# Moving choices, ranks, scatters, the exponential and the mixes to other places in an attention-plus-MoE kernel

### Which function is being tuned?

```python
def _L0_xattn_ref(hidden_states, token_ids, Wg, Wu, Wd):      # Wg = Wu = Wd = ctx, 4 experts
    expert_ids = jnp.minimum(jnp.clip(token_ids, 0, 12499) // 3125, 3)
    for e in range(4):
        g = silu(einsum('bsd,fd->bsf', hidden_states, Wg[e]))
        u = einsum('bsd,fd->bsf', hidden_states, Wu[e])
        out = where((expert_ids == e)[..., None], einsum('bsf,df->bsd', g * u, Wd[e]), out)
def _L0_ffn_ref(x, gate_w, base_gate_up, base_down, expert_gate_up, expert_down):
    base_y = _silu_mul(x @ base_gate_up) @ base_down          # the shared expert
    w, idx = top_k(softmax(x @ gate_w), 2)                    # 8 experts, the best 2 of each row
    w = w / w.sum(-1, keepdims=True)
    out = sum over e of comb[:, e:e + 1] * (_silu_mul(x @ expert_gate_up[e]) @ expert_down[e])
    return out + base_y
x = x + _L0_xattn_ref(_layernorm(x), ids, ctx, ctx, ctx)      # x is (4, 256, 256): 1,024 rows
x = x + _L0_ffn_ref(_layernorm(x), ...)                       # gate_up 256 x 1024, down 512 x 256
```

### What does the change do?

GpSimd makes chunks 2 to 6 instead of 2 to 7, and starts them only after the five norms of the ctx stage that VectorE does; the high part of chunk 7 goes to ScalarE, its low part behind the scatters. Its small root operations stand at other places between the chunks. Choices, ranks and slot rows stand earlier in the programs of VectorE and TensorE. The exponential on ScalarE and the shares on VectorE move from the end of the shared stage into the routed stage. Loads of chunks 11 to 17 are spread differently over the first routed tiles. The mixes [0,1,2], [3,4,5], [6,7], [] become [0,1,2,3], [4,5], [], [6,7], where the third list is done with the second, and the fourth behind the last low part of VectorE.

```diff
--- before.py
+++ after.py
@@ -225,8 +225,8 @@
         ALL_CH = NCH * (E + 1)
         DVE_CH = 2
 
-        POOL_CH = range(2, 8)
-        PAD_CH = 12
+        POOL_CH = range(2, 7)
+        PAD_CH = 11
         SP_PADS = 4
         spare = [aT_hi[:, 0:D], aT_hi[:, D:2 * D], aT_lo[:, 0:D]]
 
@@ -351,10 +351,11 @@
                 load_x(n + 3)
                 store_y(n)
 
-            for n in range(EARLY_CH - PAD_CH - RAW):
+            for n, some in enumerate(((15, 16), (17,))):
                 step(n)
-                load_chunk(PAD_CH + RAW + n)
-            with sp.Fori(EARLY_CH - PAD_CH - RAW, RT_TILES - 3) as n:
+                for h in some:
+                    load_chunk(h)
+            with sp.Fori(2, RT_TILES - 3) as n:
                 step(n)
             for n in range(RT_TILES - 3, RT_TILES):
                 store_y(n)
@@ -446,24 +447,38 @@
                 pool.wait_ge(r_rstd, q)
                 g.tensor_tensor(shift2[:, c], less2[:, c], rstd2[:, c], ALU.mult).then_inc(r_shift, 1)
 
-            def scatter(group):
+            def scatter_rows(i):
+                for k in range(TOPK):
+                    g.indirect_dma_start(out=xs[:, :], in_=xa[:, i, :], in_offset=None,
+                                         out_offset=bass.IndirectOffsetOnAxis(ap=slots[:, i, k:k + 1].bitcast(U32), axis=0),
+                                         ).then_inc(st_rows, 16)
+
+            def both_parts(h, between=None):
+                pool.wait_ge(ld_raw[h], 16)
+                high_part(h)
+                if between is not None:
+                    root2(between)
+                low_part(h)
+
+
+            pool.wait_ge(a_xn_dve, 5)
+            both_parts(2)
+            both_parts(3)
+            root2(1)
+            both_parts(4)
+            root2(2)
+            both_parts(5, between=3)
+            root2(4)
+            both_parts(6)
+            pool.wait_ge(r_slot, 1)
+            scatter_rows(0)
+            scatter_rows(1)
+            root2(5)
+            scatter_rows(2)
+            for group in range(1, len(GROUPS)):
                 pool.wait_ge(r_slot, group + 1)
                 for i in range(*GROUPS[group]):
-                    for k in range(TOPK):
-                        g.indirect_dma_start(out=xs[:, :], in_=xa[:, i, :], in_offset=None,
-                                             out_offset=bass.IndirectOffsetOnAxis(ap=slots[:, i, k:k + 1].bitcast(U32), axis=0),
-                                             ).then_inc(st_rows, 16)
-
-            for n, h in enumerate(POOL_CH):
-                pool.wait_ge(ld_raw[h], 16)
-                high_part(h)
-                low_part(h)
-                if n >= 1:
-                    root2(n)
-            for group in range(len(GROUPS)):
-                scatter(group)
-
-            pool.wait_ge(r_share, 1)
+                    scatter_rows(i)
             pool.wait_ge(t_back, 1)
             def load_late(h):
                 pool.wait_ge(w_los, h - RAW - DVE_CH + 1)
@@ -508,7 +523,6 @@
                 g.indirect_dma_start(out=flat_out, in_=xres[:, i, :], in_offset=None,
                                      out_offset=bass.IndirectOffsetOnAxis(ap=row_no[:, NX + i:NX + i + 1].bitcast(U32), axis=0),
                                      ).then_inc(st_out, 16)
-            pool.wait_ge(st_out, 16 * NT)
 
         @block.scalar
         def _(act):
@@ -645,6 +659,7 @@
             fa_high(0)
             silu(5)
             norm2(3)
+            high_chunk(7)
             norm_high(3)
             a_high(5)
             gate(1)
@@ -652,8 +667,8 @@
             norm_high(4)
             fa_high(1)
             gate(2)
+            norm2(5)
             high_chunk(8)
-            norm2(5)
             norm_high(5)
             fa_high(2)
             gate(3)
@@ -661,14 +676,13 @@
             fa_high(3)
             gate(4)
             high_chunk(10)
-            act.wait_ge(r_gap, 1)
-            a.activation(egap[:, :], gap[:, :], ACT.Exp).then_inc(r_exp, 1)
+            fa_high(4)
             act.wait_ge(t_ends, 1)
-            for e in range(SP_PADS, E):
+            pad(act, SP_PADS)
+            pad(act, SP_PADS + 1)
+            gate(5)
+            for e in range(SP_PADS + 2, E):
                 pad(act, e)
-            fa_high(4)
-            gate(5)
-            high_chunk(11)
             fa_high(5)
             fx_high(LEAD)
             gate(6)
@@ -681,13 +695,18 @@
                 evict(t - 1, t - (T_R0 + 1), first=isinstance(t, int) and t == T_R0 + 1)
 
             WITH_CH = EARLY_CH - PAD_CH
-            CH_BY_TILE = [2, 2, 1, 1]
+            CH_BY_TILE = [2, 2, 2, 1]
             assert sum(CH_BY_TILE) == WITH_CH
             for n, count in enumerate(CH_BY_TILE):
                 routed(T_R0 + 1 + n)
                 for h in range(PAD_CH + sum(CH_BY_TILE[:n]), PAD_CH + sum(CH_BY_TILE[:n]) + count):
                     high_chunk(h)
-            with act.Fori(T_R0 + 1 + len(CH_BY_TILE), T_R1) as t:
+            EXP_AT = T_R0 + 10
+            with act.Fori(T_R0 + 1 + len(CH_BY_TILE), EXP_AT) as t:
+                routed(t)
+            act.wait_ge(r_gap, 1)
+            a.activation(egap[:, :], gap[:, :], ACT.Exp).then_inc(r_exp, 1)
+            with act.Fori(EXP_AT, T_R1) as t:
                 routed(t)
             for t in range(T_R1, T_ALL):
                 fa_high(t - 1)
@@ -937,14 +956,14 @@
             dve.wait_ge(o_shift, 1)
             dve.wait_ge(o_tabs, 2)
             extra_at = [dve.value_load(tab_t[0:1, b:b + 1], min_val=0, max_val=NT - 1) for b in range(NX)]
+            chunk_low(0)
             x_low(0)
             norm1(1)
-            chunk_low(0)
             gated(0)
             x_low(1)
-            chunk_low(1)
             norm1(3)
             a_low(0)
+            chunk_low(1)
             gated(1)
             x_low(2)
             norm1(5)
@@ -976,29 +995,29 @@
             gated(5)
             sum_logits(0)
             add_shared(0, 0)
+            choose(0)
             norm_low(3)
-            choose(0)
             a_low(5)
             sum_logits(1)
+            slot_rows(0)
             f_gated(1)
             add_y(5)
             statistics2(5)
+            norm_low(4)
             choose(1)
-            slot_rows(0)
-            norm_low(4)
             fa_low(1)
             sum_logits(2)
+            slot_rows(1)
             f_gated(2)
             add_shared(1, 1)
             choose(2)
-            slot_rows(1)
             norm_low(5)
             fa_low(2)
             sum_logits(3)
+            slot_rows(2)
             choose(3)
+            f_gated(3)
             v.tensor_tensor(gap[:, :], top8[:, :, 1], top8[:, :, 0], ALU.subtract).then_inc(r_gap, 1)
-            f_gated(3)
-            slot_rows(2)
             add_shared(2, 2)
             fa_low(3)
             slot_rows(3)
@@ -1044,12 +1063,6 @@
             v.tensor_scalar(tab_dst[:, :], t_dst[:, :], float(RT_TILES), float(P), ALU.add, ALU.mult).then_inc(t_to, 1)
             chain(v.scalar_tensor_tensor(out=shift[:, :], in0=start_f[:, :], scalar=float(P), in1=ebase[:, :],
                                          op0=ALU.mult, op1=ALU.subtract))
-            dve.wait_ge(r_exp, 1)
-            v.tensor_scalar(den[:, :], egap[:, :], 1.0, None, ALU.add).then_inc(r_den, 1)
-            dve.wait_ge(r_den, 1)
-            v.reciprocal(share[:, 0, :], den[:, :]).then_inc(r_den, 1)
-            dve.wait_ge(r_den, 2)
-            v.tensor_tensor(share[:, 1, :], share[:, 0, :], egap[:, :], ALU.mult).then_inc(r_share, 1)
             chain(v.tensor_tensor(moved[:, :, :, :].rearrange("p i k e -> p (i k) e"),
                                   hot_e[:, :, :, :].rearrange("p i k e -> p (i k) e"),
                                   shift[:, :].unsqueeze(1).to_broadcast([P, NT * TOPK, E]), ALU.mult))
@@ -1082,7 +1095,15 @@
             with dve.Fori(T_R0 + 1, SPLIT) as t:
                 tile(t)
 
-
+            dve.wait_ge(r_exp, 1)
+            v.tensor_scalar(den[:, :], egap[:, :], 1.0, None, ALU.add).then_inc(r_den, 1)
+            dve.wait_ge(r_den, 1)
+            v.reciprocal(share[:, 0, :], den[:, :]).then_inc(r_den, 1)
+            dve.wait_ge(r_den, 2)
+            v.tensor_tensor(share[:, 1, :], share[:, 0, :], egap[:, :], ALU.mult).then_inc(r_share, 1)
+
+
+            dve.wait_ge(r_share, 1)
             dve.wait_ge(st_rows, 16 * TOPK * NT)
             turned, apart = moved[:, 0, :, :].rearrange("p k e -> p (k e)")[:, 0:NT], moved[:, 1, :, :].rearrange("p k e -> p (k e)")[:, 0:NT]
             chain(v.tensor_tensor(turned, back[:, :, 0], back[:, :, 1], ALU.is_gt))
@@ -1096,7 +1117,7 @@
             with dve.Fori(SPLIT, T_R1) as t:
                 tile(t)
 
-            MIX = [[0, 1, 2], [3, 4, 5], [6, 7], []]
+            MIX = [[0, 1, 2, 3], [4, 5], [], [6, 7]]
             assert len(MIX) == TRAIL + 2 and sum(MIX, []) == list(range(NT)) and LEAD == 6
             dve.wait_ge(t_split, 3)
```

(6 more changed lines are left out.)

### What did one profiled run look like?

The page is one execution under the profiler, slowest core; times in us unless marked ns, Lnnn a source line. Parts: engine busy times, 40 slices in busy tenths (PEclk is TensorE's granted clock), DMA queues, the critical chain, the costliest instruction groups (busy, mean ns, idle before and its releaser), DMA issues.

```text
span 235.0 us, 4680 instructions
## 1 busy us (share of the span) xinstructions
PE 203.9 (87%) x1252; PEld 172.5 (73%) x1253; DVE 115.8 (49%) x311; ACT 96.5 (41%) x187; POOL 161.0 (69%) x135
## 2 busy tenths in 40 slices
PE   6985599999779996799999999999989999999330
PEld 1454498798669884587889988898878898889230
DVE  3955947867946657232334333342332442428810
ACT  2774335454523453236753344334334334343100
POOL 5387990899975763928988998999970275734530
PEclk9999979999967999999999999999999999999955
DMA  5983627022241371554766344341221154431210
GB/s 183 362 284 101 237 89 244 8 89 92 89 156 68 114 265 49 197 206 137 230 183 211 135 155 148 142 134 51 61 67 42 48 156 124 144 112 63 73 67 0
DMA packets 19515, 31.22 MB, mean 133 GB/s; under 512 B 2640, under 2 KB 14672, under 8 KB 19504
## 3 DMA queue, kind: packets, MB, share of 16 engines
q1 hardware_dynamic: 14624, 18.62, 24.3%
q0 software_dynamic: 3744, 11.41, 14.9%
q10 hardware_dynamic: 1136, 1.06, 1.5%
HBM read 22.82 MB, written 8.26 MB: 132 GB/s over the span
## 4 chain that ended last, share of the span: by engine, by line
PE 38%; POOL 31%; DVE 14%; issue 6%; ACT 3%; DMA 3%; ACTq 1%; DVEq 1%; POOLq 1%; SPq 0%
PE ps_up L1131 19%; POOL w_lo L439 14%; POOL w_hi L428 11%; PE ps_dn L1131 11%; PE ps_at L1122 3%; POOL raw L470 2%; DVE xres L1068 2%; DMA io<-rows_in 1%; DVE xa L828 1%; PE ps_xT L1122 1%; POOL io L407 1%; DMA ids<-in_itok_BxS_dram 1%; DVE aT_lo L706 1%; DVE pick L900 1%; PE ps_rt L1235 1%
## 5 line engine op out<-in xcount | busy, mean ns | idle before, releaser
L439 POOL TENSOR_TENSOR w_lo<-raw,w_hi 128x1024 fp32r<-128x1024 f32 x25 | 59.6, 2390 | 11.6 <-ACT w_hi L522 5.7
L706 DVE TENSOR_TENSOR aT_lo<-ps_at,aT_hi 128x512 fp32r<-128x512 f32 (+1 forms) x37 | 25.2, 682 | 48.0 <-ACT aT_hi L522 48.0
L1131 PE MATMUL ps_up<-w_lo,xT_hi 128*128 (+2 forms) x126 | 39.9, 398 | 3.4 <-ACT xT_hi L522 1.5
L931 DVE TENSOR_TENSOR hid<-hid,ps_up 128x512 f32<-128x512 f32 x31 | 21.3, 687 | 36.8 <-PE ps_up L1131 36.7
L1131 PE MATMUL ps_up<-w_hi,xT_lo 128*128 (+2 forms) x126 | 36.8, 373 | 0.5 <-DVE xT_lo L706 0.5
L1131 PE MATMUL ps_up<-w_hi,xT_hi 128*128 (+2 forms) x126 | 36.7, 373 | 0.0
L428 POOL TENSOR_TENSOR w_hi<-raw,zeros 128x1024 fp32r<-128x1024 f32 x15 | 35.9, 2396 | 0.8 <-issue 0.7
L1131 PE MATMUL ps_dn<-w_hi,aT_lo 128*128 (+1 forms) x146 | 26.2, 298 | 6.7 <-DVE aT_lo L706 6.7
L1131 PE MATMUL ps_dn<-w_lo,aT_hi 128*128 (+1 forms) x146 | 27.6, 307 | 1.4 <-ACT aT_hi L522 1.4
L606 ACT ACTIVATE hid<-ps_up 128x512 f32<-128x512 f32 x31 | 18.6, 598 | 23.5 <-PE ps_up L1131 23.5
L502 POOL DMA_INDIRECT raw<-rows_done,slots x16 | 15.3, 956 | 17.9 <-issue 16.0
(11 more groups left out here) (212 smaller groups left out, 282.6 us busy)
## 6 DMA issues: line engine op xcount, KB each, us to landing
raw<-_ffn_expert_gate_up_dram SPq DMA_DIRECT2D x10, 512.0 KB, 3.4
raw<-_ffn_expert_gate_up_dram POOLq DMA_DIRECT2D x6, 512.0 KB, 3.7
io<-rows_in SPq DMA_DIRECT2D x23, 128.0 KB, 2.1
rows_done<-io SPq DMA_DIRECT2D x23, 128.0 KB
raw<-n_L_ffn_expert_down_dram SPq DMA_DIRECT2D x5, 512.0 KB, 3.4
raw<-n_L_ffn_expert_down_dram POOLq DMA_DIRECT2D x3, 512.0 KB, 3.9
raw<-in_ctx_dram SPq DMA_DIRECT2D x1, 1024.0 KB, 8.3
raw<-_L_ffn_base_gate_up_dram SPq DMA_DIRECT2D x2, 512.0 KB, 9.4
```

The costliest lines, as they stand in the source:

```text
L439: g.tensor_tensor(w_lo[:, w:w + CH], raw[:, (h % RAW) * CH:(h % RAW + 1) * CH], w_hi[:, w:w + CH], ALU.subtract).then_inc(w_los, 1)
L706: v.tensor_tensor(out, src, hi, ALU.subtract).then_inc(done, 1)
L931: v.tensor_tensor(hid[:, 0:I], hid[:, 0:I], ps_up[:, I:GU], ALU.mult).then_inc(f_act, 1)
L1131: last = m(dst, lhs(k)[a], rhs(k)[b], start=(n == 0 and k == 0), stop=(n == len(parts) - 1 and k == ks - 1))
```

### How long did it take before?

| | |
|---|---|
| time, median of 3 runs | 237.27 us (237.05 to 241.19) |
| profiled execution: its own time, its span | 237.01 us, 235.0 us |
| TensorE busy | 203.9 us, 87% of the span |
| GpSimd busy | 161.0 us, 69% |
| VectorE, ScalarE busy | 115.8 us (49%), 96.5 us (41%) |
| one high or low part of a chunk on GpSimd | 2.40 us, 2.39 us |
| one high part of a chunk on ScalarE | 1.05 us |
| one scatter of 128 rows, start to next start | 1.27 us |
| last scatter ends; first up product of the routed stage | 87.35 us; 96.05 us |
| one routed tile on TensorE, steady | 4.84 us |
| table load of ScalarE, one before the exponential and one before the next silu | 1.28 us each, at 82.31 us and 86.89 us |
| the first up product with the last expert's weights | 174.88 us |
| GpSimd's last low part ends | 174.58 us |
| last indirect write to the output starts | 227.18 us |

### Did it help?

The kernel now needs 1.8% more time.

| | before | after |
|---|---|---|
| median, same chip, 4 runs each | 239.23 us (237.05 to 242.0) | 241.98 us (241.16 to 242.3) |
| ratio after to before | | 1.0176 (95% interval 1.0103 to 1.025) |
| span of the profiled execution | 235.0 us | 240.0 us |
| ScalarE busy, instructions | 96.5 us, x187 | 129.0 us, x213 |
| TensorE busy | 203.9 us | 208.7 us |

The change made the kernel slower by 1.8% (by 1.0 to 2.5% with the interval); the prediction was 227.7 us, with a range of 223.0 to 233.0 us. TensorE's clock falls to its lower level at places that differ between runs of the same kernel, so single runs scatter by several us; ratios come from runs on one chip, and causes are read from durations in the traces.

The account below looks back on a forecast made before the run. TensorE's order of work was taken to bound the kernel up to the routed stage, then TensorE and GpSimd together. Terms 3.5 + 4.5 + 1 - 1.9 + 2.5 = 9.6 us off 237.3 gave 227.7 us, range 223.0 to 233.0.

Parts of the forecast that it names:

- one pair of table loads: Routed stage: the moved exponential's table loads cost TensorE under 1 us, hidden in the new slack.
- The choices kept out of GpSimd's way: Shared stage: with one GpSimd chunk fewer, TensorE's 2.46 us wait and most of the low clock go, about 4.5 us.
- strongest way to no gain: VectorE's choices meet GpSimd's chunks again, a 2.4 us wait and low clock return, longer GpSimd stream holds last expert: 236 us.
- The ctx stage: Two norms ahead of chunk 1's low part, GpSimd's chunks held back: TensorE's 2.29 us wait and some low clock go, about 3.5 us.
- The last silu of the shared stage: Shared stage: without the exponential's table load ahead of this silu, another 1 us less.
- The prediction's own term: Routed stage: one more low part behind the scatters lengthens GpSimd's stream to the last expert by 1.9 us.
- The end: Kernel end: four mix operations move behind the awaited low part, two into the tile before; about 2.5 us less, with earlier last write.

### Why was the prediction wrong?

The forecast added up 9.6 us of gains; the profiled span grew by 5.0 us. In us, by stage, from the starts of TensorE's transposes of hidden rows (a routed tile is named by its number, 6 the first and 28 the last; the exponential now stands between 15 and 16). The last column is a kernel in which what went wrong in this stage is put right, against before; each of these kernels also has one silu behind the exponential:

| stretch | forecast | measured | put right |
|---|---|---|---|
| start to the last ctx pair (55.74 us before) | -3.5 | +0.6 | -3.0, with one low part put back |
| to the fifth shared tile (83.72 us before) | -4.5 | +0.4 | -4.4, with a GpSimd chunk held until the choice is made |
| to tile 6 | -1 | -1.7 | -1.7, nothing to put right |
| tile 6 to tile 28 | +1.9 | +10.1 | +1.9, with that silu and one chunk load a tile |
| tile 28 to the end | -2.5 | -4.3 | -4.4, nothing to put right |

So the sizes of the terms were nearly right, and what failed is what the moved operations met at their new places. No kernel with all of these together was run, so that their sum would hold is not shown; the clock differs between the traces, too, and 0.4 us of the -3.0 us lie ahead of the ctx stage. Of the 8.2 us that the stretch from tile 6 to tile 28 took over its forecast, the loop's table loads are 5.0 us, the order of the chunk loads 1.7 us, and a low clock behind a wait, which a second trace of the same program did not have, 1.4 us.

**The main cause: two table loads in every tile behind the exponential.** The prediction charged the moved exponential with one pair of table loads, under 1 us, hidden in slack. In the changed kernel the loop of routed tiles behind it holds two table loads of 1.28 us in each of 13 tiles, one ahead of a copy and one ahead of the silu. The tiles take 5.31 us on average in place of 4.85 us (5.5 us over 12 of them), and the exponential's own tile 6.88 us (2.0 us more); against that, the tile that took 1.2 us more in the kernel before, as TensorE waited for GpSimd's last weights, no longer does. That makes 6.4 us from tile 15 to tile 28, more than the whole loss of 5.0 us between the profiled spans. One silu of one column between the exponential and the loop took all 26 of these loads out; the tiles went back to 4.85 us, tile 15 to tile 28 took 5.0 us less, and the kernel took 235.8 us, 0.978 of before on the same chip (interval 0.970 to 0.985), where the change had taken 1.0176 of before on another. The remaining 1.4 us of the 6.4 us is the single pair that the prediction had in mind: it cost TensorE 1.3 us in its tile. Moving only the exponential and the shares on the kernel before made the same 6.4 us (70.6 us from tile 15 to tile 28 against 64.2 us). With the exponential put back to its old place, and the loop still split in two, no load was left in the loop, so the split is not the cause. What follows from this for how the loads are placed is inferred and not shown: a loop body is entered once with the exponential's table and then with silu's, and one body must serve both; why the copy gets a load of its own stays open. The Trainium skill, "ScalarE activation tables: per-element evaluation and per-set limits", section "Table sets in the compiler and the runtime", says that the back end places table loads per block; the trace agrees, the same two loads stand in all 13 rounds of the body. Its section "What a function is on this engine" gives 1283 ns for one load, which is what each load here took.

**The choices kept out of GpSimd's way: wrong.** The prediction took 4.5 us off the shared stage, since GpSimd has one chunk fewer and would be done at the second choice of experts. It was, but the first choice now stood ahead of a low part that TensorE waits for, and met GpSimd's chunk 6: its two operations took 1.71 and 2.36 us, each ending as a GpSimd operation ended, and TensorE waited 3.92 us, not 2.46 us as before. With chunk 6 held until that choice was made they took 0.21 and 0.18 us, and the kernel took 231.79 us, 4.0 us less than with the silu behind the exponential alone. The prediction had named such a meeting, with 236 us, as its strongest way to no gain, and didn't look for the place. The Trainium skill, "SBUF — State Buffer", section "SBUF: two separate sides", says that VectorE and GpSimd lock a shared pair of ports for a whole instruction, and that on VectorE an operation with two operands in SBUF takes part in it. The trace agrees: the held operations (hot_e, both, and the adds of the extra rows, 1.03 and 2.00 us) have both operands in SBUF, while low parts that read PSUM ran in 0.68 us beside GpSimd. The prediction checked the collision it had seen, not the new timing of every operation of that kind.

**The ctx stage: the mechanism was right, the sum left out its price.** The prediction took 3.5 us off by having GpSimd's chunks start behind two norms of VectorE. The norms went from 3.46 to 0.73 us as forecast. But a low part of 1.23 us of a weight chunk went ahead of TensorE's first operand; the wait there rose from 0.54 to 1.67 us, and the granted clock was 0.50, the lower of its two levels, from 23 to 29 us. And GpSimd's chunks, started later, now held the adds of the extra rows, so that TensorE waited another 1.33 us at 42.23 us. So the stage took 0.6 us more, and the first routed tile came only 0.8 us earlier and not some 9 us. With that low part put back the kernel took 233.08 us, 2.7 us less than with the silu behind the exponential alone; about 0.9 us of it is seen by the fourth up product with the clock full in both traces, and the rest can't be ascribed, as the clock's falls differ between runs (0.50 at 62 to 65 us with the silu alone, 0.83 here). The wait for the adds stayed there (1.32 us), and no run takes it away.

**The last silu of the shared stage: right.** The prediction took 1 us off, for the table load that no longer stands ahead of it. From the up product of the sixth shared tile to the first transposes of the first routed tile, 15.84 us became 14.11 us, and the wait of 1.04 us for that silu's hidden rows is gone; with the exponential put back to its old place it is there again, 0.90 us.

**The routed stage's start: a cost that was not in the sum.** The two chunk loads put ahead of a tile's rows in SyncE's program made TensorE wait 2.16 us for these rows, with a clock of 0.52 behind it, and GpSimd 2.13 us for a high part: tile 6 to tile 15 took 3.7 us more. In a second trace of the same program up to there, which had full clock behind the same wait, it took 2.2 us more. With one load a tile both waits vanished and it took 0.6 us more; by the medians the kernel gained 0.7 us over the one with the silu alone (235.06 against 235.8 us), within scatter. The prediction's own term was that GpSimd's stream of weight parts up to the last expert grows by 1.9 us. Counted from the transposes of tile 6, its last low part ended at 74.7 us before, at 78.5 us in the changed kernel, and at 76.6 us with one load a tile: the 1.9 us were right, and the order of the loads added as much again.

**The end: right, and undersized.** The mixes moved behind the last low part cut TensorE's wait from 3.83 to 1.08 us. The way from the last transposes to the last write got 3.1 us shorter, and the last write's own end 1.6 us; 2.5 us were forecast. The last write's own end takes 7.8 us in the two kernels with the old end and 6.2 us in all six with the new one, and the way to it 9.2 us in those two and 6.1 us in five of the six (6.5 us in one), whatever the clock does there. Whether the wait for all writes that was dropped from GpSimd's program is behind the 1.6 us was not tried.

### What carries over to other kernels?

An activation of another table set just ahead of a loop can put table loads into every round of it: count the table loads in the compiled program, and end the part ahead of the loop with the function that the loop ends with. An operation of VectorE whose operands all lie in SBUF can last until GpSimd's operation beside it ends (0.21 us became 1.71 us, 0.18 us became 2.36 us), so when programs are reordered, look at where every such operation lands and at what stands behind it, and hold the GpSimd chunk rather than the choice. Measure a stream that sets the pace from a fixed event (here the first routed tile) and not from the start: the absolute end of GpSimd's last low part moved by 3.1 us, its distance from tile 6 by 3.9 us.

### What did the runs show of the hardware that was not expected?

- A cast of four numbers was held for 2.39 us in the kernel before (62.41 us), while a cast of six at 57.92 us took 0.16 us with a GpSimd operation running. They differ in shape, two row tiles against three; no run tells whether this is what sets them apart.
- The two norms, which have one tensor operand, were held as well: 3.46 us together beside GpSimd's chunk, 0.73 us with GpSimd idle. The same program, with GpSimd's first chunk 1.5 us earlier, gave 4.77 us for the norms and 4.11 us for a low part of a chunk on VectorE that took 1.22 us, and a wait of 6.7 us on TensorE in place of 2.29 us. So this collision differs from run to run.
- The same wait of 1.67 us on TensorE, at the same place, was followed by a granted clock of 0.50 in the changed kernel, and by full clock in the one with the silu behind the exponential. This fall and the one behind the wait for a tile's rows go with 2.9 us between these two traces, in the part where the programs are the same.
- ScalarE busy for 2.57 us more in a tile costs TensorE only 0.46 us of it (5.31 against 4.85 us): it had that much idle time in the tile, and what shows is the delay of the high part and of the silu.
